# Attention: the product with V for two pairs of heads in one burst, with four buffers of probabilities

### Which function is being tuned?

```python
def _L0_xattn_ref(x, cond, wq, bq, wkv, bkv, wp, bp):
    H = 16; Dh = C // H                      # x: 16 x 64 x 256, cond: 16 x 1601 x 256
    q = _qdq(x) @ _qdq(wq).T + bq
    kv = cond @ wkv.T + bkv
    k, v = jnp.split(kv, 2, axis=-1)
    ...
    attn = jax.nn.softmax(jnp.einsum('bnhd,bmhd->bhnm', q, k) * scale, axis=-1)
    o = jnp.einsum('bhnm,bmhd->bnhd', attn, v).reshape(B, N, C)
    return _qdq(o) @ _qdq(wp).T + bp

x = x + _L0_xattn_ref(_layernorm(x), ctx_2048, ...)
x = x + _L0_attn_ref(_layernorm(x), ...)     # a recurrent memory, not touched
x = x + _L0_ffn_ref(_layernorm(x), ...)      # experts, not touched
```

### What does the change do?

The product with V is no longer made in each pair for the pair before. It is made after chunk 1 of the even pairs, for the two pairs before, one behind the other; the odd pairs have none. The probabilities of up to four pairs are then alive, so there are four buffers (two new ones of 128 partitions by 1664 float32), and ACT's wait before it fills one looks three pairs further back. The last two pairs of the last batch are multiplied after the loop. No product is added or left out.

```diff
-        prob = [rows_room[:, CI * CTX:CI * CTX + KCH], weights_room[:, 0:KCH]]
+        more_prob = sb("more_prob", [P, 2 * KCH])
+        prob = [rows_room[:, CI * CTX:CI * CTX + KCH], weights_room[:, 0:KCH], more_prob[:, 0:KCH], more_prob[:, KCH:2 * KCH]]
...
-        def before(b, g, u):
-
-            return (b, g - 1, u) if g > 0 else (b - 1, PAIRS - 1, 1 - u)
+        def before(b, g, u, back):
+
+            return (b, g - back, u) if g >= back else (b - 1, PAIRS + g - back, 1 - u)
...
-                if n == 0 and not (first and g < 2):
-
-                    act.wait_ge(pv_done, b * PAIRS + g - 1)
+                if n == 0 and not (first and g < 4):
+
+                    act.wait_ge(pv_done, b * PAIRS + g - 3)
...
-                act.activation(prob[g % 2][:, m0:m0 + w], keyed[n % 2][:, 0:w], ACT.Exp,
+                act.activation(prob[g % 4][:, m0:m0 + w], keyed[n % 2][:, 0:w], ACT.Exp,
...
-                                        prob[g % 2][0:rows, m0 + k * STEPS:m0 + (k + 1) * STEPS],
+                                        prob[g % 4][0:rows, m0 + k * STEPS:m0 + (k + 1) * STEPS],
...
-                        if n == 1 and not (first and g == 0):
-                            times_v(*before(b, g, u), first)
+                        if n == 1 and g % 2 == 0 and not (first and g == 0):
+                            for back in (2, 1):
+                                times_v(*before(b, g, u, back))
...
-            times_v(BATCH - 1, PAIRS - 1, 1, False)
+            for g in range(PAIRS - 2, PAIRS):
+                times_v(BATCH - 1, g, 1)
             turn_out(BATCH - 1, 1)
```

More of the change, by code:

```diff
@@ L630, in key_scores, with times_v @@
                 ins.then_inc(key_scored, 1)
-            def times_v(b, g, u, first):
+            def times_v(b, g, u):
                 pe.wait_ge(exp_done, (b * PAIRS + g + 1) * NCH)
@@ L636, in times_v @@
                     pe.wait_ge(v_out, (b + 1) * len(VTILES))
-                if g == 0 and not first:
+                if g == 0 and b:
                     pe.wait_ge(o_copied, b)
```

### What did one profiled run look like?

One profiled execution on the slowest core, in us unless ns is written; L12 is line 12 of the kernel. 1 busy time (PEld: TensorE's weight loads), 2 busy tenths in 40 slices (PEclk: granted clock), 3 DMA queues, 4 the chain that ended last, 5 costly groups with the idle time before them and its releaser, 6 DMA issues. The chain is left out here.

```text
span 1387.9 us, 36601 instructions
## 1 busy us (share of the span) xinstructions
PE 1267.5 (91%) x14742; PEld 874.5 (63%) x14742; DVE 934.0 (67%) x2101; ACT 668.4 (48%) x1347; POOL 174.8 (13%) x225
## 2 busy tenths in 40 slices
PE   4799999999999999999579879998699999999997
PEld 2477777777777777777445356775456665556664
DVE  8666666666666766666468768777756666666665
ACT  5465666666566666666427522111444344444342
POOL 3322222222222222220000000110000000000000
PEclk9999999999999999999879979997799999999999
DMA  5634434334344334333200000000153434343342
GB/s 172 156 97 121 107 88 108 100 106 120 97 121 113 91 100 108 98 73 73 63 6 1 0 1 1 1 1 1 29 150 107 130 107 122 116 120 118 113 126 72
DMA packets 56436, 119.12 MB, mean 86 GB/s; under 512 B 13744, under 2 KB 27312, under 8 KB 56304
## 3 DMA queue, kind: packets, MB, share of 16 engines
q1 hardware_dynamic: 56304, 117.22, 30.8%
HBM read 74.41 MB, written 1.84 MB: 55 GB/s over the span
## 5 line engine op out<-in xcount | busy, mean ns | idle before, releaser
L477 DVE TENSOR_REDUCE mx<-bank 128x1 f32<-128x384 f32 (+1 forms) x512 | 282.8, 568 | 131.6 <-PE bank L605 131.2
L628 PE MATMUL bank<-qblk,kT 98*128 98x128 f16 (+1 forms) x1664 | 177.6, 219 | 9.2 <-ACT weights_room L378 6.8
L605 PE MATMUL bank<-kT,qblk 96*128 96x384 f16 (+1 forms) x512 | 171.6, 337 | 15.4 <-issue 10.2
L289 POOL TENSOR_TENSOR ctx<-rows_room,ctx 128x384 f16<-128x384 f32 (+1 forms) x128 | 121.3, 952 | 424.9 <-DVE ctx L466 415.4
L628 PEld LDWEIGHTS bank<-qblk,kT 98*128 98x128 f16 (+1 forms) x1664 | 125.1, 99 | 59.7 <-ACT qblk L383 9.6
L1896 ACT ACTIVATE hidh<-hid 128x512 f16<-128x512 f32 x96 | 60.4, 629 | 196.1 <-DVE hid L1954 196.1
L378 ACT ACTIVATE rows_room<-bank 128x384 f32<-128x384 f32 (+1 forms) x256 | 131.4, 516 | 38.7 <-PE bank L628 38.3
L378 ACT ACTIVATE weights_room<-bank 128x384 f32<-128x384 f32 (+1 forms) x256 | 129.8, 515 | 36.5 <-PE bank L628 35.7
L591 PE MATMUL bank<-wkvh,ctx 128*128 128x256 f16 (+1 forms) x832 | 144.1, 274 | 0.0
L471 DVE SCALAR_TENSOR_TENSOR kl<-bank,bk_scaled,kh 128x384 f16<-128x384 f32 (+1 forms) x128 | 80.6, 632 | 75.1 <-ACT kh L360 74.7
L585 PE MATMUL bank<-ctx,wkvh 128*128 128x384 f16 (+1 forms) x512 | 109.4, 336 | 10.6 <-POOL ctx L289 10.2
(11 more groups left out here) (303 smaller groups left out, 2136.2 us busy)
## 6 DMA issues: line engine op xcount, KB each, us to landing
rows_room<-in_ctxT_dram SPq DMA_DIRECT2D x32, 800.5 KB, 4.3
kT<-kh SPq DMA_DIRECT2D x256, 100.1 KB, 2.2
cw<-cw_rows SPq DMA_DIRECT2D x188, 128.0 KB, 2.6
kT<-kl SPq DMA_DIRECT2D x128, 100.1 KB, 2.2
wgu<-in_guT_dram SPq DMA_DIRECT2D x48, 256.0 KB, 2.7
wd<-in_downT_dram SPq DMA_DIRECT2D x48, 128.0 KB, 2.5
q_rows<-v SPq DMA_DIRECT2D x24, 64.0 KB, 2.0
ctx<-in_x_dram SPq DMA_DIRECT2D x1, 1024.0 KB, 5.9
```

Of the source, the lines that this page charges most:

```text
L289: pool.tensor_tensor(ctx_hl[u][1][:, j, c0:c0 + w], raw[:, j, c0:c0 + w], ctx_hl[u][0][:, j, c0:c0 + w], ALU.subtract).then_inc(ctx_low, 1)
L477: dve.tensor_reduce(mx[:, h, p, n:n + 1], score[n % 2][:, 0:COLS[n][1]], AX.X, ALU.max).then_inc(mx_done, 1)
L605: pe.matmul(score[n % 2][:, 0:w], qblk[u][0:STACK, g, :, :].rearrange("p h q -> p (h q)"), kT[u][0:STACK, g, c0:c0 + w], start=True, stop= ...
L628: ins = pe.matmul(keyed[n % 2][0:rows, s * P:(s + 1) * P], kT[u][:, g, m0:m0 + rows], qblk[u][:, g, :, :].rearrange("p h q -> p (h q)"), s ...
```

### How fast was the old version?

| what | value |
|---|---|
| time, median of 3 | 1390.7 us (1388.82 to 1391.07) |
| the profiled execution's own time | 1389.91 us |
| its span | 1387.9 us |
| PE busy | 1267.5 us (91%) |
| PE's weight loads busy | 874.5 us (63%) |
| DVE busy | 934.0 us (67%) |
| ACT busy | 668.4 us (48%) |
| POOL busy | 174.8 us (13%) |
| stretch 71 to 680 us, where the products with V lie: PE busy | 590.90 us of 609 |
| the same stretch: DVE, ACT busy | 397.13 us, 378.07 us |
| granted clock of PE in that stretch | 1.00 |

### Faster or slower?

Change in run time: +1.0%.

| | before | changed |
|---|---|---|
| time, median | 1390.88 us | 1405.05 us (1403.85 to 1409.37) |
| ratio to before, 95% interval | | 1.0102 (1.0081 to 1.0123) |
| span of the profiled execution | 1387.9 us | 1402.6 us |

The account below looks back on a forecast made before the run. The prediction took PE to bound the attention, busy 590.90 of 609 us. Uncovered shifts cost 25 us, other merges give 7 and DVE's catching up 6: +12 us, so 1403 us, between 1390 and 1413.

Parts of the forecast that it names:

- The loss in pairs 3 and 7: Before the shifts' turnings: 31 merges leave PE idle about 1.1 us each and cost 0.8 us each, +25 us.
- the product go to pairs 2 and 6: Products of pairs 3 and 7: said to move to pairs 2 and 6, with the even pair growing by 0.8 us.
- The term of 6 us: Longer even bursts: DVE catches up, so waits such as 0.26 us before the scores shrink, saving 6 us.
- The reading of the wait before the turnings: Shifts' turnings in the loop: all but one of 31 already wait for DVE, 7.8 us together.
- The gain of the other merges: The 33 merges that uncover no shifts: each gives 0.2 us, 7 us together.
- each merge saves an entry: Merged products on PE: each merge removes one entry and exit, 64 x 0.2 = 13 us before losses.
- The size of an entry: PE at a product with V: entry and exit take 0.2 us of about 1.0; its 52 loads take 0.79.
- The strongest way to the other side: Even bursts: DVE and ACT catch up, shifts come earlier, whole 13 us saved, 1378 us; faster by over 0.2% given 0.10.
- the theory: Odd pairs left bare: only the turnings of the shifts in pairs 3 and 7 suffer from a missing product.

### Why was the prediction right in its direction and size, and where a step was off?

The forecast was 1403 us, slower by 12; the changed kernel took 1405.05 us, slower by 14.2.

**The cause.** Before the change, the product with V in pairs 3 and 7 ran on PE while DVE finished the shifts, which PE turns right after it. DVE's chain, not PE's work, set when the turning could start, so the product was free there. The change moved it into pair 4 and into pair 0 of the next batch, where PE is the bound, and PE idles in its old place. PE's loads wait for the shifts 34.4 us instead of 5.6. Pairs 3 and 7 without a product take 5.31 and 4.20 us, with one 5.43 and 4.21, while pairs 4 and 0 grew by 0.78 and 0.80. With single products put back ahead of the turnings, and the merges into pairs 2 and 6 kept, the kernel took 1387.83 us, 0.9977 (0.9958 to 0.9995) of the kernel before. With the shifts made a pair earlier in both kernels, the one with double products took 1385.14 us and the other 1391.56: the wait taken away, the loss is gone. The four buffers alone, with one product in each pair, took 1391.90 us, 0.9999 (0.9979 to 1.0019) of the kernel before, so they cost nothing.

**Why DVE's chain is so long.** From the scores ahead of it to the turning, pair 7 takes 1.20 us in the changed kernel, and 0.91 of them are one operation of DVE on 128 x 4 numbers. Right before it DVE's cast of the context releases a subtraction of 0.92 us on POOL. The subtraction starts 0.03 us before DVE's operation and ends 0.03 us before its end, in 28 of 32 places in the kernel before and in the changed one. In the four places without it the operation takes 0.17 us. With the shifts a pair earlier and double products, seven places have POOL's subtraction start 0.64 us ahead, and there DVE's operation takes 0.31 us. So DVE's operation seems to be held until POOL's is done; no run took the subtraction away. Pair 7 of batch 14 in the changed kernel, which has neither the cast nor the subtraction, comes nearest: 0.34 us from scores to turning, PE waits 0.29 instead of 1.17, and the pair takes 3.38 us instead of 4.20. The prediction took DVE's chain as given.

**The loss in pairs 3 and 7: nearly right, with two terms that missed.** The forecast was that 31 products of 0.8 us would no longer hide a wait, 25 us, less 6 us because DVE catches up in the long even pairs, so 19. The wait forecast for each turning was 1.1 us, and 34.4 us in 31 is 1.1. Measured, the two merges lose 0.66 and 0.79 us a batch; 1.45 x 15.5 batches is 22 us. The prediction had the product go to pairs 2 and 6; it goes to pairs 4 and 0, which makes no difference to the sum, as pairs 4 and 0 grow by as much. The term of 6 us was put too high: the catching up exists but is small, as the waits of PE's loads for the row maxima fell only from 5.6 to 4.1 us.

**The reading of the wait before the turnings: wrong in its count.** The prediction said that all but one of the 31 turnings waited already, 7.8 us together. That row adds the wait of the weight load and the wait of the matmul behind it, and counts the same turning up to twice. The loads alone waited 5.6 us, 22 times. Nine turnings had no wait, and there a part of the product was real PE time. Six of the nine came behind a stop of PE of 0.5 to 1.1 us at the first plain scores of pair 3, where the program waits for the next batch's K, and the other three lie in the last two batches, where POOL doesn't hold DVE. In the changed kernel such stops fall into the wait for the shifts and cost nothing more: pair 3 takes 5.31 us in every batch from 1 to 13, where it took up to 5.81. This is why a product taken out of pair 3 cost 0.7 us and not 0.8.

**The gain of the other merges: right in sum.** The forecast was 0.2 us for each of 33, 7 us. Measured, the merge out of pair 5 gives 0.21 us a batch and the one out of pair 1 0.19, so 0.40 x 16 = 6 us. The step that failed is that each merge saves an entry, that is, what PE pays to pass from other work to a group of narrow products and back. In pair 1 the turning of the outputs came right behind the product and shared its entry; alone it waits 0.17 us for its own, 2.6 us in 15 batches, and pair 1 is shorter by 0.89 us where pair 5 is shorter by 0.99. What evens it out is pair 2, where PE waits 0.25 us for row maxima instead of 0.38. The turnings of the shifts are of the same kind: where their wait for DVE was taken away, 29 of them waited 6.0 us for "issue". The size of an entry was nearly right: with the two products parted by a chunk of scores, and nothing else changed, the kernel took 1421.97 us, 16.9 more than with them back to back, 0.27 us for each of 63 more entries. The lengths of the pairs give 0.23, and the profile puts 0.17 to 0.21 of it ahead of the first load. The Trainium skill, "TensorEngine Tiling (Array Packing)", section "Tiling Modes", says that changing the tiling mode drains the engine, and that changing only the tile doesn't. The traces fit that, though no row shows the mode: the idle time stands ahead of the first narrow product of a group, and not between the two products, which load 104 times in 1.58 us.

**How near the number came is partly luck.** The measured terms, 22 and 6 us, make 16 where the forecast had 12. In the traces the attention from its first `key_scores` to its last turning of outputs grew by 15.8 us, and what lies behind it, the same program in both, took 1.9 us less in the execution profiled. In the eight traces taken that part takes 703.3 to 711.1 us, so 1.9 is within its scatter.

**The strongest way to the other side: rightly given little.** It was that the catching up of ACT and DVE would bring the shifts forward. DVE's chain starts from scores that PE makes after the double product, and pair 7 still has 1.20 us from its scores to the turning, where it had 1.22.

**Where the theory was too narrow.** With double products in pairs 3, 5 and 7, single ones in 0 and 1 and none in pairs 2, 4 and 6 the kernel took 1396.51 us, where I had expected 1376. The wait for the shifts was gone, but in pair 2 PE waited 1.38 us on average for row maxima, behind DVE's output of the batch before, and in pair 4 0.35 us. A further part of the miss is stops of PE in pair 5 that no run explains, 6.4 us in the trace. The wait for row maxima, grown from 5.6 to 14.5 us, is also why earlier shifts gave the kernel before nothing. Here DVE's chain bounds pairs 2, 3 and 7 once PE has no product in them, and does not bound pairs 1 and 5: bare, they are 0.9 and 1.0 us shorter.

### What carries over to other kernels?

An engine that is 97% busy (PE was, for 590.90 of 609 us) can still be off the bound in some places: ask of each piece of work that is to be moved what the next wait behind it is, and whether that wait would only grow by the piece's length. Work that stands between an engine and a late result is free where it is and costs its whole length where it goes. Then ask why the result is late: here 0.75 of DVE's 1.2 us came with a subtraction of POOL that DVE itself had released a moment before, and no run here places it elsewhere. Merging to save a switch paid here only where the neighbours on both sides were of the other kind, and where the place left bare was not bounded by another engine.

### What was not expected of the hardware?

An operation of DVE on 128 x 4 numbers took 0.17 us with POOL idle and 0.90 to 0.92 us beside a subtraction of POOL of 0.92, and ended 0.03 us after it; DVE's next operation on the same numbers, with POOL done, took 0.17. It seems to be held by POOL, which no run tested.

Small narrow matmuls of other operations seem to share the entry of the product beside them. The turning of the outputs (64 stationary columns) behind a product (17 columns) showed no idle time put down to "issue"; alone it shows 0.17 us. The turning of the shifts (2 columns) alone shows 0.21.
